# Adding the experts' rows to their output places tile by tile, and pairing two small matmuls as row tiles, in an audio tower with routed experts

## The chip, the cores and the metric

One core of a Trainium2 chip runs the whole program. Every time is in microseconds of device time from the first to the last instruction of a launch (the span), or of the whole launch as the runs measure it. TensorE is PE in the rows, its weight loads PEld; VectorE is DVE, ScalarE is ACT, GpSimd is POOL; the queue that SyncE issues DMAs from is SPq, GpSimd's is POOLq.

## The reference

64 audio clips of 20,000 samples go through seven strided convolutions with layernorm and GELU, which leave 62 tokens of 128 channels a clip, 3,968 tokens in all. A projection makes 192 channels of each. Then:

```python
h = tok(x)
h = h + attn(layernorm(h))            # linear attention within a clip, 12 heads
z = layernorm(h)
route_c = argmax(z @ Wsc + bsc)       # one of 4 "common" experts for every token
dropped = rank of the token within its expert >= 3968 / 4
route_u = argmax(z @ Wsu + bsu)       # one of 4 "unique" experts, used for dropped tokens alone
ffn_e(z) = gelu(z @ W1[e] + b1[e]) @ W2[e] + b2[e]      # 192 -> 768 -> 192, erf GELU, float32
out = h + scale_c * ffn_c[route_c](z) + dropped * scale_u * ffn_u[route_u](z)
```

## The kernel before, in words

The program is written engine by engine, with semaphores set by hand; each engine runs its instructions in the order of the code. All matmuls are float32 but for a few bf16 broadcasts.

**Tower and attention.** 32 bodies, one per pair of clips, run the convolutions (line 1131), their statistics (lines 1145 and 1160, as column and row tiles) and the attention of the pair six bodies back, as nine small stages `a0` to `a8` (PE: `attention`, line 1164). The last pairs' attention runs in a drain behind the loop. Stage 6 adds the attention to `hp` and writes the sum twice: to `h2` in SBUF, where all of h stays until the end (line 738), and to `hb`, from which the second layernorm is made (line 739). Stage 7 writes the normed row to `x2`.

**Routing.** After the last logits VectorE finds each token's expert and its place in a list that is sorted by expert and cut into tiles of 128 rows: 34 common and 28 unique tiles (`COMMON`, `UNIQUE`; 62 together). GpSimd scatters the rows of `x2` to these places in HBM (`xs_dram`, line 490, 32 indirect DMAs of 128 rows). Meanwhile SyncE loads all experts' weights (lines 415 to 421). Which tokens are dropped needs a threshold, found bit by bit in 27 steps (`next_bit` on VectorE, `count_bit` on PE, line 1266): 12 of them (`EARLY`) before the first tile, the others three to each two tiles.

**The tile loop.** For a tile t (buffers k = t % 2): SyncE loads its 128 rows (line 425); PE transposes them (`transpose`, lines 1284 and 1285: channels 0 to 127, and 128 to 191) and VectorE copies the result to `xt_ch` (`channel_major`); VectorE copies the expert's first weights to `w1_cur` (`first_weights`, lines 969 and 970: the second is 65 rows, 64 of weights and one of bias); PE's `up` makes six chunks of 128 hidden units, each from one matmul over 128 channels (line 1294) and one over 64 channels and a row of ones that meets the bias (line 1295); ScalarE's `hidden` takes the GELU in two instructions (line 606); PE's `down` adds six matmuls of 192 columns (line 1304); VectorE's `expert_rows` adds the second bias (line 982), and SyncE stores the tile (line 429). PE's order is up(t+1), transpose(t+2), down(t), and again.

**The end.** GpSimd gathers every token's common row (line 497, once the common tiles are stored, beside the unique tiles) and then its unique row (line 503, once all tiles are stored). VectorE multiplies by the weights `wm` and adds to `h2` (lines 1032 and 1040), and SyncE writes `h2` out in four parts (line 458).

Of the kernel before, what the change touches and what calls it, by code (L numbers as in the profile page):

```python
# [46 lines left out]
TRASH = [ROWS, ROWS + PAIRS * P]  # L47

# [62 lines left out]
def audio_tower(nc, xt, w0, wc, aff, projw, projb, wqkv, bq, bkv, wproj, bproj, wr, br, w1, b1, w2, b2,  # L111
                ident, center, ones, onesq, gmask, rmask, vmask, amask, valid, bmask, tri, iota, ids, select, select0, partm,
                xs_dram, yc_dram, yu_dram, out):
    with ExitStack() as ctx:
# [105 lines left out]
        h2 = sb("h2", [P, NT, C2])  # L220
        x2 = sb("x2", [P, NT, C2])
        lg = sb("lg", [P, NT, 2 * NE])
        x2_flat = x2[:].rearrange("p j n -> p (j n)")
        h2_flat = h2[:].rearrange("p j n -> p (j n)")
# [38 lines left out]
        w_load = sem("w_load")  # L263
        scattered = [sem("scattered_c"), sem("scattered_u")]
        gathered_c = sem("gathered_c")
        gathered_u = [sem(f"gathered_u{q}") for q in range(4)]
# [6 lines left out]
        down_ps = sem("down_ps")  # L273
        y_sb = sem("y_sb")
        y_store = [sem("y_store0"), sem("y_store1")]
        mixed_c = sem("mixed_c")
        mixed_u = sem("mixed_u")
        small_load = sem("small_load")
        stored = sem("stored")
# [11 lines left out]
        w1_all = take(2 * NE * 2 * FF)  # L291
        w2_all = take(2 * NE * FC * C2)
        w1_cur = [take(2 * FF).rearrange("p (c f) -> p c f", c=2) for _ in range(2)]
        hid = [take(FF).rearrange("p (f n) -> p f n", f=FC) for _ in range(2)]
        xt_tok = [take(C2) for _ in range(2)]
# [13 lines left out]
        src = sb("src", [P, 2, PAIRS], U32)  # L309
        expert = sb("expert", [P, TILES], I32)  # L310
        zrow = sb("zrow", [P, C2])

        HID_BANKS = [(0, 4), (4, FC)]
# [3 lines left out]
        EARLY = 12  # L317
        N_WLOADS = 33
        OLD = DEPTH - 1

# [47 lines left out]
        yu = w1_all[:, 0:PAIRS * C2].rearrange("p (j n) -> p j n", j=PAIRS)  # L368

        @block.sync  # L370
        def _(sp):
            for dst, src in [(id_sb[:], ident), (onesq_sb[:], onesq), (gmask_sb, gmask), (rmask_sb[:], rmask),
                             (vmask_sb[:], vmask), (ones_pp[:], ones), (center_sb, center), (amask_sb[:], amask),
                             (valid_sb[:], valid), (bmask_sb[:], bmask),
                             (tri_sb[:], tri), (iota_sb[:], iota), (ids_sb[:], ids),
# [30 lines left out]
            for c in range(0, TILES, 2):  # L406
                sp.dma_start(xs_dram[c * P:(c + 2) * P, :].rearrange("(a p) n -> p a n", p=P),
                             zrow[:].unsqueeze(1).to_broadcast([P, 2, C2])).then_inc(cleared, 16)
            with sp.Fori(0, PAIRS - 1) as i:
                sp.wait_ge(xn_ready, i + 1)  # L410
                load_pair(i + 1)


            sp.wait_ge(logits_done, 1)
            for e in range(2 * NE):
                at_e = w1_all[:, e * 2 * FF:(e + 1) * 2 * FF]
                sp.dma_start(at_e[:, 0:FF], w1[e * C2:e * C2 + P, :]).then_inc(w_load, 16)  # L417
                sp.dma_start(at_e[0:CB, FF:2 * FF], w1[e * C2 + P:(e + 1) * C2, :]).then_inc(w_load, 16)  # L418
                sp.dma_start(at_e[CB:CB + 1, FF:2 * FF], b1[e:e + 1, :]).then_inc(w_load, 16)
                sp.dma_start(w2_all[:, e * FC * C2:(e + 1) * FC * C2].rearrange("p (c n) -> p c n", c=FC),  # L420
                             w2[e * FF:(e + 1) * FF, :].rearrange("(c p) n -> p c n", p=P)).then_inc(w_load, 16)
# [5 lines left out]
            def store_tile(t, k, rows):  # L427
                rows, row = (yc_dram, t * P) if rows == "common" else (yu_dram, (t - COMMON) * P)
                sp.dma_start(rows[bass.ds(row, P), :], y_tok[k]).then_inc(y_store[k], 16)

            def steps(g, rows):
# [182 lines left out]
        def _(dve):  # L614
# [350 lines left out]
            def first_weights(t, k, free=True):  # L965
                e = dve.value_load(expert[0:1, bass.ds(t, 1)], min_val=0, max_val=2 * NE - 1)
                if free:
                    dve.wait_ge(hid_ps, 2 * t - 2)
# [455 lines left out]
```

## Time and profile before

| | |
|---|---|
| runs | 2722.99, 2720.32, 2722.82; median 2722.82 us |
| the profiled execution | 2722.51 us, span 2720.7 us |
| busy in the span | PE 2467.2, PEld 1336.1, DVE 1287.4, ACT 1301.9, POOL 175.1 us |
| mean granted TensorE clock | 0.943 of 2.4 GHz |
| last PE instruction starts | 2626.0 us |

The page gives the busy time of each engine in the span and in 40 slices of it. Two stretches differ from the rest: about 2230 to 2300 us, where PE has little to do while tokens are routed, and the end from 2627 us, where PE does nothing. In rows of the time line the first number is the start, the second the length in us; "x12" are twelve records merged; a float32 matmul leaves two records, and so do its weight loads. The record of a matmul is longer than its share of the engine, since matmuls are pipelined: what one costs is read from start to start. "64*128" behind a PE row is the part of the array that the weights take, contraction by output.

### The profile page before, as it was taken

How to read it: one execution, taken by the hardware profiler on the slowest of the kernel's cores; microseconds unless marked ns; L12 is line 12 of the kernel's file. 1: busy time of each engine (PE TensorE's matmuls, PEld its weight loads, DVE VectorE, ACT ScalarE, POOL GpSimd, SP SyncE). 2: the span in 40 equal slices, each digit the busy share in tenths (PEclk: the TensorE clock that was granted, in tenths of full speed). 3: DMA queues.
4: the chain of work that ended last, by engine and by line, in shares of the span. 5: the costliest groups of instructions: out<-in, count | busy, mean ns of one | idle time of the engine just before them, and what ended most of it. 6: DMA issues, size and time to landing. Idle time of an engine off the chain costs nothing.

```text
span 2720.7 us, 46473 instructions
## 1 busy us (share of the span) xinstructions
PE 2467.2 (91%) x14824; PEld 1336.1 (49%) x14825; DVE 1287.4 (47%) x3529; ACT 1301.9 (48%) x2015; POOL 175.1 (6%) x206
## 2 busy tenths in 40 slices
PE   3999999999999999999999999999999772989960
PEld 1444444444444444444444444444444442989960
DVE  2454444555445554445444554544554444553341
ACT  1556665555555555555555555555554210323310
POOL 2000000000000000000000000000000004042221
PEclk7999999999999999999999999999999755999985
DMA  5000000000000000000000000000000015122212
GB/s 160 6 5 9 5 5 6 5 5 5 5 5 5 5 5 5 5 7 7 5 5 5 5 5 5 5 5 5 5 0 1 1 36 156 35 77 67 65 50 64
DMA packets 59572, 58.25 MB, mean 21 GB/s; under 512 B 12136, under 2 KB 55240, under 8 KB 59408
## 3 DMA queue, kind: packets, MB, share of 16 engines
q1 hardware_dynamic: 53392, 45.19, 6.2%
q0 software_dynamic: 6144, 12.59, 1.7%
q8 instruction: 21, 0.34, 0.1%
q14 instruction: 15, 0.12, 0.0%
HBM read 36.21 MB, written 21.53 MB: 21 GB/s over the span
## 4 chain that ended last, share of the span: by engine, by line
issue 82%; PE 11%; POOL 2%; DVE 1%; SPq 1%; DMA 1%; POOLq 0%; DVEq 0%; ACT 0%
PE ps_r L1304 4%; PE ps_l L1294 2%; PE ps_l L1295 2%; PE ps_y L1294 2%; PE ps_y L1295 1%; POOL pool L503 1%; SPq L417 0%; DMA pool<-in_w 0%; PE ps_a L1268 0%; PE ps_v L1284 0%; SPq L418 0%; POOL pool L468 0%; PE ps_v L1285 0%; POOL trs L479 0%; DMA pool<-yu_dram,src 0%
## 5 line engine op out<-in xcount | busy, mean ns | idle before, releaser
L1131 PE MATMUL ps_y<-pool 128*128 128x500 f32 (+2 forms) x3262 | 1436.3, 572 | 0.0
L1131 PEld LDWEIGHTS ps_y<-pool 128*128 128x128 f32 x3262 | 563.4, 191 | 535.2 <-issue 504.7
L539 ACT ACTIVATE pool<-ps_y 128x500 f32<-128x500 f32 (+1 forms) x521 | 305.7, 587 | 898.5 <-PE ps_y L1131 898.5
L698 DVE TENSOR_TENSOR pool<-pool,ps_r 128x1000 f32<-128x1000 f32 x262 | 313.1, 1195 | 372.7 <-PE ps_r L1160 371.6
L543 ACT ACTIVATE pool<-pool,aff_sb 128x1000 f32<-128x1000 f32 (+2 forms) x330 | 332.8, 1030 | 23.7 <-DVE pool L698 23.7
L540 ACT ACTIVATE pool<-ps_y 128x500 f32<-128x500 f32 (+1 forms) x521 | 303.2, 582 | 0.0
L659 DVE TENSOR_SCALAR pool<-ps_v 128x125 f32<-128x125 f32 (+1 forms) x165 | 48.9, 312 | 375.9 <-PE ps_v L1145 374.8
L479 POOL TENSOR_TENSOR trs<-tv,mhalf 128x1 f32<-128x1 f32 x64 | 35.3, 551 | 2180.4 <-DVE tv L713 2180.4
L1160 PEld LDWEIGHTS ps_r<-pool,select_sb 32*128 32x128 bf16 x2084 | 60.5, 92 | 215.6 <-issue 161.9
L533 ACT ACTIVATE pool<-ps_l,aff_sb 128x1000 f32<-128x1000 f32 x128 | 151.4, 1183 | 7.1 <-PE ps_r L1094 6.5
L1094 PE MATMUL ps_l<-pool 20*128 20x500 f32 x512 | 145.4, 645 | 9.8 <-ACT pool L533 8.5
L533 ACT ACTIVATE pool<-ps_r,aff_sb 128x1000 f32<-128x1000 f32 x128 | 151.7, 1185 | 0.0
L1145 PEld LDWEIGHTS ps_v<-pool,onesq_sb 128*32 128x32 f32 x4168 | 108.1, 110 | 85.9 <-issue 82.1
L1094 PE MATMUL ps_r<-pool 20*128 20x500 f32 x512 | 145.4, 645 | 0.0
L1145 PE MATMUL ps_v<-pool,onesq_sb 128*32 128x125 f32 (+1 forms) x4168 | 143.9, 274 | 0.7 <-ACT pool L539 0.7
L1304 PE MATMUL ps_r<-pool 128*128 x744 | 132.1, 328 | 0.2 <-ACT pool L606 0.2
L1160 PE MATMUL ps_r<-pool,select_sb 32*128 32x125 bf16 (+1 forms) x2084 | 106.5, 218 | 22.9 <-DVE pool L679 19.7
L1304 PEld LDWEIGHTS ps_r<-pool 128*128 128x128 f32 x744 | 120.2, 191 | 1.6 <-issue 1.5
L606 ACT ACTIVATE pool<-ps_l 128x512 f32<-128x512 f32 (+1 forms) x62 | 30.4, 490 | 152.1 <-PE ps_l L1295 149.8
L606 ACT ACTIVATE pool<-ps_y 128x512 f32<-128x512 f32 (+1 forms) x62 | 30.4, 490 | 132.5 <-PE ps_y L1295 132.5
L1094 PEld LDWEIGHTS ps_l<-pool 20*128 20x128 f32 x512 | 39.1, 186 | 87.2 <-issue 63.5
L1294 PE MATMUL ps_y<-pool 128*128 128x128 f32 x372 | 74.8, 283 | 6.6 <-DVE pool L976 6.6
(248 smaller groups left out, 2543.7 us busy)
## 6 DMA issues: line engine op xcount, KB each, us to landing
pool<-in_xt SPq DMA_DIRECT2D x480, 19.5 KB
xs_dram<-zrow SPq DMA_DIRECT2D x31, 192.0 KB, 2.9
pool<-xs_dram SPq DMA_DIRECT2D x62, 96.0 KB, 1.9
pool<-in_w SPq DMA_DIRECT2D x8, 576.0 KB
yc_dram<-pool SPq DMA_DIRECT2D x34, 96.0 KB
pool<-in_w SPq DMA_DIRECT2D x8, 384.0 KB
out_dram<-h SPq DMA_DIRECT2D x8, 372.0 KB
yu_dram<-pool SPq DMA_DIRECT2D x28, 96.0 KB
```

The costliest lines, as they stand in the source:

```text
L533: nc.scalar.activation(act0[:, r:r + 3:2, :, 0:Q], banks[:, :, 0:N].rearrange("p a (b q) -> p a b q", b=2), ACT.Gelu, bias=aff_sb[:, 1, 0: ...
L539: nc.scalar.activation(sq[:, s % 4, 0:n], ps_y[:, bank, 0:n], ACT.Square).then_inc(sq_done, 1)
L540: nc.scalar.activation(ycp[:, 4 * half + s % 4, 0:n], ps_y[:, bank, 0:n], ACT.Identity).then_inc(ycopy_done, 1)
L543: return nc.scalar.activation(dst, src, ACT.Identity if layer == 7 else ACT.Gelu, bias=aff_sb[:, 1, layer:layer + 1], scale=aff_sb[:, 0, l ...
L698: tt(y, y, ps_r[:, :, 0:N], ALU.mult).then_inc(norm_done, 1)
L1094: last = mm((ps_l0, ps_r)[g // 2][:, g % 2, 0:N], w0r[p0:p0 + 2 * TAPS0, u, :], xnorm[p0:p0 + 2 * TAPS0, h, :], start=True, stop=True)
L1131: last = mm(ps_y[:, bank, at_s:at_s + n].rearrange("p (b q) -> p b q", b=2), wcv[:, TAP0[layer] + k, :], row, start=(k == 0), stop=(k == l ...
L1145: last = mm(ps_v[QUAD * j:QUAD * (j + 1), 0:w], onesq_sb[:, q, :], sq[:, j, q * w:(q + 1) * w], start=(q == 0), stop=(q == 3))
L1160: last = mm(ps_r[:, a, q * w:(q + 1) * w], select_sb[QUAD * j:QUAD * (j + 1), q, :], parts[QUAD * j:QUAD * (j + 1), 0:w].bitcast(BF16)[:, ...
L1294: mm(at_f, w1_cur[k][:, 0, f * P:(f + 1) * P], xt_ch[k][:, 0, :], start=True, stop=False)
L1295: last = mm(at_f, w1_cur[k][0:CB + 1, 1, f * P:(f + 1) * P], xt_ch[k][0:CB + 1, 1, :], start=False, stop=True)
L1304: last = mm(out_banks[k][:, 0:C2], hid[k][:, f, :], w2_all[:, bass.ds(e * (FC * C2) + f * C2, C2)], start=(f == 0), stop=(f == FC - 1))
```

## The change

1. **Tile by tile to the output.** h goes to HBM when stage 6 has made it (`store_h2`, two DMAs a pair; `h2` in SBUF is gone, and stage 0 of the next pair waits until `hb` is stored). Each scattered row carries two more numbers: the routing weight and the token's place in the output (`XW` = 194 columns); rows of no token carry a place beyond the end, which the DMAs leave out. `channel_major` copies the two to `meta_w` and `meta_id`. For each tile GpSimd fetches the base rows (of h for a common tile, of the output for a unique one) by an indirect DMA to `base_tok` (`base_rows`), VectorE makes y * weight + base (a second instruction in `expert_rows`), and GpSimd scatters the rows to the output (`put_rows`). Tile stores, the gathers, the mixing loops and the writes of `h2` at the end are gone. Before the first unique tile's base rows GpSimd waits until all common rows have landed.
2. **The unique tokens' scatter** is spread over tiles 12 to 31, one or two DMAs a tile, among the new ones.
3. **Row tiles.** Chunks of even number take channels 0 to 127 in the long matmul and 128 to 191 in the short one; chunks of odd number 64 to 191 and 0 to 63. The short ones, of 64 channels without a bias row, lie in opposite halves of the array and stand as pairs; the order is two long, two short, three times. The even chunks are in one PSUM bank, the odd ones in the other.
4. **Bias in the GELU**: ScalarE takes six activations of 128 columns a tile, with the bias as a column of `w1_cur`, in place of two; `up` signals once. `first_weights` waits for them instead of for PE, and is one copy of 1,158 columns.
5. **Weights** are laid out by the host so that an expert takes two DMAs of 4.6 KB a partition; VectorE waits for the common half ahead of the first tile, for the unique half later.
6. `EARLY` is 18 instead of 12: six more steps of the threshold come before the first tile.

```diff
+XW = C2 + 2
+WE = FF + FF // 2 + FC
...
-        EARLY = 12
+        EARLY = 18
+        PLACE_AT = 12
...
+            def store_h2(p):
+                which = att_set(p)
+                sp.wait_ge(att_sb[which], att_count(p) * ATT + 8)
+                for b in range(2):
+                    sp.dma_start(h2_dram[bass.ds(p * (2 * T6) + b * T6, T6), :],
+                                 att_sets[which]["hb"][PAD6 * b:PAD6 * b + T6, :]).then_inc(h_stored[which], 16)
...
             def steps(g):
                 for k in range(2):
-                    sp.wait_ge(xt_ps, 2 * g + (k + 1))
+                    sp.wait_ge(xt_sb, 2 * g + (k + 2))
                     load_tile((2 * g + 2 + k) * P, k)
-                    if rows[k]:
-                        sp.wait_ge(y_sb, 2 * g + (k + 2))
-                        store_tile(2 * g + (k - 1), 1 - k, rows[k])
...
+            def base_rows(t, rows):
+                pool_e.wait_ge(xt_sb, t + 2)
+                if t >= 2:
+                    pool_e.wait_ge(y_sb, t + 1)
+                nc.gpsimd.indirect_dma_start(base_tok[t % 2], None, rows, offset(ap=meta_id[:, t:t + 1], axis=0),
+                                             bounds_check=TOKENS - 1, oob_is_err=False).then_inc(base_load[t % 2], 16)
+            def put_rows(t):
+                pool_e.wait_ge(y_sb, t + 3)
+                nc.gpsimd.indirect_dma_start(out, offset(ap=meta_id[:, t:t + 1], axis=0), y_tok[t % 2], None,
+                                             bounds_check=TOKENS - 1, oob_is_err=False).then_inc(y_store[t % 2], 16)
+            for t in range(COMMON):
+                base_rows(t, h2_dram)
+                if t:
+                    put_rows(t - 1)
+                if t == PLACE_AT:
+                    pool_e.wait_ge(placed, 2)
+                if t >= PLACE_AT:
+                    turns = COMMON - 2 - PLACE_AT
+                    for j in range(min(PAIRS, PAIRS * (t - PLACE_AT) // turns), min(PAIRS, PAIRS * (t - PLACE_AT + 1) // turns)):
+                        place(1, j)
+            put_rows(COMMON - 1)
+            for k in range(2):
+                pool_e.wait_ge(y_store[k], 16 * COMMON // 2)
+            for t in range(COMMON, TILES):
+                base_rows(t, out)
+                if t > COMMON:
+                    put_rows(t - 1)
+            put_rows(TILES - 1)
...
             def hidden(t, k):
-                for c, (f0, f1) in enumerate(HID_BANKS):
+                act.wait_ge(hid_ps, t + 1)
+                for f in range(FC):
+                    last = nc.scalar.activation(hid[k][:, f, :], up_banks[k][:, f % 2, f // 2 * P:(f // 2 + 1) * P], ACT.Gelu,
+                                                bias=w1_cur[k][:, FF + FF // 2 + f:FF + FF // 2 + f + 1])
...
             def expert_rows(t, k, turn):
...
                 nc.vector.tensor_tensor(y_tok[k], out_banks[k][:, 0:C2], b2_flat[:, bass.ds(e * C2, C2)],
-                                        ALU.add).then_inc(y_sb, 1)
+                                        ALU.add).then_inc(y_sum, 1)
+                dve.wait_ge(y_sum, t + 1)
+                dve.wait_ge(base_load[k], 16 * turn + 16)
+                nc.vector.scalar_tensor_tensor(y_tok[k], y_tok[k], meta_w[:, bass.ds(t, 1)], base_tok[k],
+                                               ALU.mult, ALU.add).then_inc(y_sb, 1)
...
             def up(t, k):
-                        mm(at_f, w1_cur[k][:, 0, f * P:(f + 1) * P], xt_ch[k][:, 0, :], start=True, stop=False)
-                        last = mm(at_f, w1_cur[k][0:CB + 1, 1, f * P:(f + 1) * P], xt_ch[k][0:CB + 1, 1, :],
-                                  start=False, stop=True)
+                for m in range(FC // 2):
+                    for a in range(2):
+                        mm(up_banks[k][:, a, m * P:(m + 1) * P], w1_cur[k][:, (2 * m + a) * P:(2 * m + a + 1) * P],
+                           xt_ch[k][:, a, :], start=True, stop=False)
+                    for a in range(2):
+                        p0 = CB * (1 - a)
+                        last = mm(up_banks[k][:, a, m * P:(m + 1) * P], w1_cur[k][p0:p0 + CB, FF + m * P:FF + (m + 1) * P],
+                                  xt_ch[k][p0:p0 + CB, 1 - a, :], start=False, stop=True)
+                last.then_inc(hid_ps, 1)
```

How the built instructions stand, at the two places on which the sum rests. On PE, before, the end of an `up` and what follows it near the end of the program; line 1294 is the long matmul, 1295 the short one, 1284 and 1285 are the transposes:

```order
L1294 MATMUL ps_l<-pool 128x128
L1295 MATMUL ps_l<-pool 128x128
L1284 MATMUL ps_v<-id_sb,pool 128x128 [waits xt_sb,x_load1]
L1285 MATMUL ps_v<-id_sb,pool 64x128
L1300 TENSOR_LOAD expert
```

and the whole `up` of that tile now, where line 1313 is the long matmul, 1317 the short one, and 1303 and 1304 are the transposes:

```order
L1313 MATMUL ps_l<-pool 128x128 [waits w1_ready,xt_sb]
L1313 MATMUL ps_l<-pool 128x128
L1317 MATMUL ps_l<-pool 128x128 x2
L1313 MATMUL ps_l<-pool 128x128 x2
L1317 MATMUL ps_l<-pool 128x128 x2
L1313 MATMUL ps_l<-pool 128x128 x2
L1317 MATMUL ps_l<-pool 128x128 x2
L1303 MATMUL ps_v<-id_sb,pool 128x128 [waits xt_sb,x_load1]
L1304 MATMUL ps_v<-id_sb,pool 128x128
```

Long and short matmuls took turns one by one, six of each, and now stand two and two, the last pair right ahead of the transposes. On POOL, all indirect DMAs behind the first 32 before:

```order
L490 DMA xs_dram<-x,dest 16128x192 [waits placed]
L490 DMA xs_dram<-x,dest 16128x192 x31
L497 DMA x<-yc_dram,src 128x192 [waits y_store1,y_store0,scattered_u]
L497 DMA x<-yc_dram,src 128x192 x31
L503 DMA pool<-yu_dram,src 128x192 [waits y_store1,y_store0]
L503 DMA pool<-yu_dram,src 128x192 x31
```

and now, at tiles 12 to 14, where the unique tokens' scatter (line 485) begins between base rows (493) and put rows (498):

```order
L493 DMA pool<-h_dram,meta_id 128x192 [waits y_sb,xt_sb]
L498 DMA out_dram<-pool,meta_id 3968x192 [waits y_sb]
L485 DMA xs_dram<-x,dest 16128x194 [waits placed]
L493 DMA pool<-h_dram,meta_id 128x192 [waits y_sb,xt_sb]
L498 DMA out_dram<-pool,meta_id 3968x192 [waits y_sb]
L485 DMA xs_dram<-x,dest 16128x194 x2
```

Three bursts of 32 became a chain in which every tile has a fetch and a scatter, each behind a wait on VectorE.

## Rows read from the trace of the kernel before

**Rows 1.** Busy time per stretch: us, then PE, PEld, DVE, ACT, POOL, clock, DMA share, GB/s.

```profile
68.00:2200.00 2132.00, 2091.23 (x12256) 991.60 (x12254) 1054.08 (x2764) 1183.66 (x1833) 33.63 (x61) 0.98 0.02 5
2440.00:2480.00 40.00, 40.00 (x316) 40.00 (x315) 15.27 (x41) 12.98 (x20) 8.85 (x9) 1.00 0.21 64
```

**Rows 2.** Chain that ended last, tile loop: start, length, what.

```profile
2326.32 2.21 PE ps_r L1304 x12
2369.10 2.21 PE ps_r L1304 x12
2414.07 1.95 PE ps_r L1304 x12
2617.77 1.95 PE ps_r L1304 x12
```

**Rows 3.** Time line of PE within one tile: start, length, line, what.

```profile
2566.21 0.38 PE L1294 MATMUL ps_l<-pool 128*128 128x128 f32 x2
2566.43 0.39 PE L1295 MATMUL ps_l<-pool 65*128 65x128 f32 x2
2568.89 0.27 PE L1284 MATMUL ps_v<-id_sb,pool 128*128 128x128 f32 x1
```

**Rows 4.** Time line from the last tile to the end.

```profile
2626.45 0.36 DVE L982 TENSOR_TENSOR pool<-ps_r,b_sb 128x192 f32<-128x192 f32 x1 [1.59 <-PE ps_r L1304]
2647.06 60.91 SPq L458 DMA_DIRECT2D out_dram<-h  x8
2673.88 4.09 DVE L1040 SCALAR_TENSOR_TENSOR h<-pool,wm,h  x8 [5.81 <-DMA pool<-yu_dram,src]
```

**Rows 5.** Time line of PE in the tower, around matmuls over 64 rows.

```profile
1018.28 0.91 PE L1184 MATMUL ps_a<-pool 64*128 64x384 f32 x2
1019.12 2.78 PE L1131 MATMUL ps_y<-pool 128*128 128x500 f32 x6
1042.01 0.59 PE L1198 MATMUL ps_a<-pool 64*128 64x192 f32 x2
1042.53 1.11 PE L1131 MATMUL ps_y<-pool 128*128 128x500 f32 x2
```

**Rows 6.** The same, around four matmuls in four row tiles.

```profile
1025.24 0.69 PE L1094 MATMUL ps_l<-pool 20*128 20x500 f32 x2
1025.26 0.69 PE L1094 MATMUL ps_r<-pool 20*128 20x500 f32 x2
1026.30 1.10 PE L1131 MATMUL ps_y<-pool 128*128 128x500 f32 x2
```

**Rows 7.** POOL's time line in the first scatter; indirect DMAs, us from issue to landing.

```profile
2296.28 0.96 POOL L490 DMA_INDIRECT xs_dram<-x,dest  x1 [0.30 <-issue]
2297.55 0.96 POOL L490 DMA_INDIRECT xs_dram<-x,dest  x1 [0.30 <-issue]
...
xs_dram<-x,dest POOLq DMA_INDIRECT x64, 2.3
pool<-yu_dram,src POOLq DMA_INDIRECT x32, 3.7
```

**Rows 8.** A wait of DVE ahead of the threshold; two of its steps on PE.

```profile
DVE pool L960 <- DMA pool<-in_w: 14.3, 1, 14.3
...
2273.38 0.59 PE L1268 MATMUL ps_a<-cnt,ones_pp 128*128 128x4 f32 x2 [26.33 <-DVE cnt L917]
2275.48 0.59 PE L1268 MATMUL ps_a<-cnt,ones_pp 128*128 128x4 f32 x2 [1.51 <-DVE cnt L917]
```

**Rows 9.** Time line of ACT and DVE: today's GELU, a smaller activation, first weights' copy.

```profile
2563.35 0.60 ACT L606 ACTIVATE pool<-ps_y 128x512 f32<-128x512 f32 x1 [3.57 <-PE ps_y L1295]
2562.72 0.56 DVE L969 COPY pool<-pool 128x768 f32 x1 [0.59 <-issue]
...
2226.92 0.28 ACT L522 ACTIVATE pool<-ps_l 128x128 f32<-128x128 f32 x1 [9.31 <-PE ps_l L1194]
```

**Rows 10.** Time line of DVE in the drain: the write of h that goes.

```profile
2229.38 0.36 DVE L738 TENSOR_TENSOR h<-ps_l,pool 128x192 f32<-128x192 f32 x1 [4.67 <-PE ps_l L1198]
```

More of the change, by code:

```diff
@@ L410, in _ @@
+            with sp.Fori(0, DEPTH + 1) as i:
                 sp.wait_ge(xn_ready, i + 1)
                 load_pair(i + 1)
+            with sp.Fori(0, PAIRS - DEPTH - 2) as p:
+                sp.wait_ge(xn_ready, p + (DEPTH + 2))
+                load_pair(p + (DEPTH + 2))
+                store_h2(p)
+            for p in (PAIRS - DEPTH - 2, PAIRS - DEPTH - 1):
+                store_h2(p)
+            for what, k in drain_order():
+                if what == "att" and k[1] == 6:
+                    store_h2(k[0])
@@ L414, in _ @@
             sp.wait_ge(logits_done, 1)
+            for q in range(2):
+                sp.wait_ge(h_stored[q], 32 * N_ATT[q] + 16)
             for e in range(2 * NE):
[L416 to L419, printed above, removed]
@@ L424, in load_tile, with steps @@
             def load_tile(row, k):
                 sp.dma_start(xt_tok[k], xs_dram[bass.ds(row, P), :]).then_inc(x_load[k], 16)
[L427 to L431, printed above, removed]
+            def steps(g):
                 for k in range(2):
-                    sp.wait_ge(xt_ps, 2 * g + (k + 1))
+                    sp.wait_ge(xt_sb, 2 * g + (k + 2))
@@ L441, in _ @@
                 load_tile(k * P, k)
-            steps(0, (None, "common"))
-            with sp.Fori(0, half - 2) as g:
-                steps(g + 1, ("common", "common"))
+            with sp.Fori(0, half - 1) as g:
+                steps(g)
             sp.wait_ge(scattered[1], 16 * PAIRS)
-            steps(half - 1, ("common", "common"))
-            steps(half, ("common", "unique"))
-            with sp.Fori(0, UNIQUE // 2 - 2) as g:
-                steps(g + (half + 1), ("unique", "unique"))
-            for t in range(TILES - 3, TILES):
-                sp.wait_ge(y_sb, t + 3)
-                store_tile(t, t % 2, "unique")
-            for q in range(4):
-                sp.wait_ge(mixed_u, (q + 1) * 8)
-                for b in range(2):
-                    sp.dma_start(out[8 * q:8 * q + 8, b, :, :].rearrange("j t n -> t j n"),
-                                 h2[PAD6 * b:PAD6 * b + T6, 8 * q:8 * q + 8, :]).then_inc(stored, 16)
-            sp.wait_ge(stored, 16 * 8)
+            with sp.Fori(0, UNIQUE // 2) as g:
+                steps(g + (half - 1))
         XLOADS = RES0 + 1
@@ L627, in _ @@
                 nc.vector.memset(spare(), 0.0).then_inc(att_sb[q], 1)
+            for q in range(2):
+                nc.vector.memset(spare(), 0.0).then_inc(h_stored[q], 16)
+            nc.vector.tensor_copy(x2[:, :, C2 + 1], rows_sb[:])
             nc.vector.tensor_copy(select_sb[:], select_f)
@@ L887, in token_rows @@
                 then(nc.vector.tensor_reduce(row(22), mat(16).rearrange("p e j -> p j e"), AX_X, ALU.add))
-                then(nc.vector.tensor_copy(src[:, u, :], row(20)))
                 then(nc.vector.tensor_scalar(row(22), row(22), -1.0, 1.0, ALU.mult, ALU.add))
@@ L1018, in _ @@
             two_tiles(done + 2, lambda: expert_tiles(BITS + 3), lambda: tile_experts(1), lambda: token_rows(1))
-            with dve.Fori(0, TILES // 2 - 2 - done - 3) as g:
+            with dve.Fori(0, half - 2 - done - 3) as g:
                 two_tiles(g + (done + 3))
+            dve.wait_ge(w_load[1], 16 * 2 * NE)
+            with dve.Fori(0, TILES // 2 - half) as g:
+                two_tiles(g + (half - 2))
             first_weights(TILES - 1, 1)
```

154 lines of the change are left out of this document (68 added, 86 removed).

## The prediction, made before the changed kernel ran

> **What bounds the kernel now.** I read the busy time by stretch first [rows 1]. In the tower, 68 to 2200 us, PE is busy 2091 of 2132 us; in the tile loop it is busy for the whole of its 40 us, VectorE for 15.3 and ScalarE for 13.0 of them. The change leaves the tower's matmuls alone, so I go to the tile loop and what lies behind it. In the chain that ended last [rows 2] every tile has one row of its six down matmuls. From 2414.07 to 2617.77 there are 42 tiles, 4.85 us each. Between 2326.32 and 2369.10, where three steps of the threshold lie in every two tiles, eight tiles take 5.35 each. Within a tile [rows 3] a matmul of 128 columns costs 0.22 us from start to start, whether over 128 or 65 rows: twelve are 2.68, the transposes 0.22 (2568.89 to the next block at 2569.11), the down block 1.95, together 4.85. So a tile is PE's streaming time and nothing else. Behind the last tile [rows 4], VectorE's last row ends at 2626.81; mixing goes on until 2677.97, the output DMAs are issued until 2707.97, and the span ends at 2720.7. These 93.9 us have no PE at all.
>
> **The end.** All of the 93.9 us goes: the last tile needs one more VectorE instruction, which at the mixing row's rate is 4.09 / 8 = 0.5 us [rows 4], one scatter on POOL, 1.27 us from start to start [rows 7], and its landing, 2.3 us for the scatters and 3.7 for the gathers of before. That is 4.1 to 5.5; I take 5 with semaphores. **Gain 88.9.** The earlier gathers were hidden beside tiles, so their removal is worth nothing.
>
> **The pairs.** Six short matmuls become three pairs. What happens when a pair shares the array no row of the tile loop shows; the nearest rows are in the tower. Four matmuls of 500 columns in four row tiles start within 0.02 us of each other and take 1026.30 - 1025.24 = 1.06 us together [rows 6], where one alone streams 0.325 * 500 / 192 = 0.85 (0.325 is a sixth of the down block). So row tiles do overlap, and the group pays 0.21 extra. The same extra stands at single matmuls over 64 rows between full ones [rows 5]: 192 columns take 1042.53 - 1042.01 = 0.52 instead of 0.325, 384 columns 1019.12 - 1018.28 = 0.84 instead of 0.65. Both are 0.19 to 0.20 over: the price of a block whose two edges change the shape of the array. The 65-row matmuls of before have no such edge [rows 3], since they fill the array as 128 rows do.
>
> The Trainium skill, "TensorEngine Tiling (Array Packing)", section Tiling Modes, has a rule that speaks against the change: changing the tiling mode, as against changing the tile, drains TensorE. By that rule the trace's 0.2 us is what each change of shape costs, and the rows agree.
>
> Per tile: three pairs instead of six matmuls save 3 * 0.223 = 0.67. The shapes now run full, pair, full, pair, full, pair, full: six changes, each two half-edges, 6 * 0.2 = 1.2. Net **+0.53 a tile, 5.38 in place of 4.85; 62 tiles, +33 us.** Bounds: pairs that overlap at no price give -0.67 a tile (-41.5 in all), changes at full price without overlap +1.2 (+74). I take both effects from rows 5 and 6, since both are float32 rows at the same full clock in tight sequence.
>
> **What lies beside the tile.** ScalarE: six activations of 128 columns, at 0.28 each, are 1.7 us against 0.60 for the first of today's two [rows 9]. They end before the down block that precedes VectorE's next copy of weights, so the new wait of `first_weights` for them ends first. That copy, 0.56 * 1158 / 768 = 0.84, replaces two of 0.56. VectorE uses 1.85 us a tile now [rows 1] and gets about 1 more, of 5.38. POOL gets two indirect DMAs a tile, 2.5 us, and in tiles 12 to 31 another 1.6, together 3.6 * 1.27 = 4.6 [rows 7]: under 5.38. The round trip that matters is from one tile's result to the result two tiles later: scatter 1.27, up to two of the unique scatter 2.5, fetch 1.27, landing 3.7, two VectorE instructions 0.9: 9.6 us against 10.8 for two tiles. Queued behind a late fetch would be VectorE's next weights, and behind them PE. It is covered, by 1.2 us at the tightest. Stores of h and the loads by SyncE have a whole body or two tiles of cover: nothing.
>
> **Threshold steps.** Three steps cost two tiles 1.0 us [rows 2]. Six steps leave the tiles: **-2.1.** In front they cost 6 * 2.1 = 12.6 us on VectorE [rows 8], where it now waits 14.3 us for weights that it need not have yet; POOL's first scatter goes on until 2298.5 anyway [rows 7]. Nothing there.
>
> **Small terms.** The wait of the first unique fetch for the last common scatter: 1.27 + 3.7 + 1.27 + 3.7 + 0.5 = 10.4 us for a step that has 5.4, with about a tile of slack on PE. And VectorE has about 0.5 us more a tile where it sets the pace already (seven tiles from 2369.10 to 2414.07 take 6.4 each [rows 2]). Together **+4** (0 to 9). The second write of h in the drain, 0.28 us from its start to that of the next instruction [rows 10] for some four pairs, and one DMA and two small VectorE instructions more at the start, cancel: nothing.
>
> **Sum.** -88.9 + 33 - 2.1 + 4 = -54. The profiled execution took 2722.5 us (span 2720.7), 0.3 below the median of the runs, so **2668.** Bounds of this case alone: edges of 0.19 to 0.22 and small terms of 0 to 9 give 2660 to 2685.
>
> **Rivals.**
> - *Pairs at no price.* Tile 4.18. For it: four tiles do overlap [rows 6]. Against it: the 0.2 stands at every change of shape in rows 5 and 6. -88.9 - 41.5 - 2.1 + 4 is -128.5; but POOL's 4.6 in tiles 12 to 31 then binds, 20 * 0.4 = 8: 2602. Chance 0.08. The Trainium skill, on the same page, section Overview, gives up to twice the speed for a contraction of 64 or less, which alone would be this rival; no row here shows a change of shape without its price.
> - *Half the price,* because weights of a pair load into the half that is done: edges of 0.1, tile 4.78, -88.9 - 4 - 2.1 + 4: 2631. Chance 0.07.
> - *No overlap of pairs,* since both of a pair follow straight on each other with records of high and low passes: tile 6.05, 2668 + 41.5 = 2710. Against it, the equal starts in rows 6. Chance 0.08.
> - *Slower: the fetch paces the loop.* A fetch between scatters in one queue has no row before. The gain without the tile term is 87 us, so it is gone when a tile takes 4.85 + 87 / 62 = 6.25, a round trip of 12.5. Mine is 9.6. If a fetch lands in 7.5 us, twice the row's 3.7, it is 13.4, a tile 6.7, +115: 2750. The place is VectorE's last instruction of each tile, waiting for the base rows. Chance 0.05.
>
> **How the numbers follow.** My case has 0.72. A measurement of this kernel tells some 0.2% (5 us) from no change. Only the last rival lies above; faster 0.94, same 0.01, slower 0.05. The range leaves out the first and the last rival (0.13) and reaches from half the price to no overlap: 2630 to 2710.
>
> **What would show it.** Right: PE starts the down blocks 5.4 us apart in the quiet tiles; the two of a pair start together, with 0.42 from a pair's start to the next long matmul and 0.65 for two long ones; after the last tile some 5 us; PE full in the tile loop. Wrong: tiles at 4.2 (no price), at 6 with pairs one behind the other, or VectorE waiting for base rows by more than a microsecond in most tiles, with PE idle behind it; or an end longer than 8 us.

## The result, and the profile of the changed kernel

The changed kernel takes 2674.72 us (median of 4 runs, 2673.95 to 2675.94), the kernel before 2722.4 beside it (2720.32 to 2722.99): ratio 0.9827, 95% interval 0.9812 to 0.9842. The forecast was 2668.0 with a range of 2630 to 2710, and faster with a chance of 0.94. The profiled execution took 2673.95 us with a span of 2672.2, against 2722.51 and 2720.7 before: 48.5 us less, where the sum of the forecast had 54.

I cut both spans at the same two places: VectorE's first routing row (the tower is over) and VectorE's last row (the last tile is over).

| stretch | before | after | measured | forecast |
|---|---|---|---|---|
| start to first routing row | 2234.53 | 2239.89 | +5.4 | 0 |
| first routing row to VectorE's last row | 392.3 | 423.8 | +31.5 | +34.9 (33 - 2.1 + 4) |
| from there to the end of the span | 93.9 | 8.5 | -85.4 | -88.9 |

The page's busy times, and the same stretch of the tile loop as in [rows 1]:

```profile
PE 2508.8 (94%) x14824; PEld 1327.5 (50%) x14825; DVE 1266.7 (47%) x3495; ACT 1343.8 (50%) x2263; POOL 252.1 (9%) x267
```

```profile
2440.00:2480.00 40.00, 40.00 (x290) 34.33 (x290) 15.98 (x45) 16.72 (x46) 28.93 (x28) 1.00 0.29 87
2560.00:2600.00 40.00, 40.00 (x290) 34.30 (x288) 16.06 (x45) 16.71 (x46) 16.48 (x15) 1.00 0.18 50
```

PE is still busy for all 40 us at full clock, so the tile is still PE's. It does 290 matmul records where it did 316: the tile has become longer. POOL has gone from 8.85 us to 28.93 while it places the unique rows, and to 16.48 later. The chain that ended last has the new tile (rows 2 were the old one):

```profile
2531.44 1.95 PE ps_r L1326 x12
...
2653.68 1.95 PE ps_r L1326 x12
2658.62 4.11 PE ps_r L1326 x24
```

23 tiles lie between 2531.44 and 2653.68, **5.315 us each** where 4.85 stood. One tile on PE's time line, from its twelve up matmuls to its down block (L1313 are two long matmuls, L1317 a pair; compare [rows 3]):

```profile
2597.01 0.61 PE L1313 MATMUL ps_l<-pool 128*128 128x128 f32 x4
2597.54 0.49 PE L1317 MATMUL ps_l<-pool 64*128 64x128 f32 x4
2597.96 0.71 PE L1313 MATMUL ps_l<-pool 128*128 128x128 f32 x4
2598.61 0.49 PE L1317 MATMUL ps_l<-pool 64*128 64x128 f32 x4
2599.03 0.71 PE L1313 MATMUL ps_l<-pool 128*128 128x128 f32 x4
2599.67 0.49 PE L1317 MATMUL ps_l<-pool 64*128 64x128 f32 x4
2600.09 0.33 PE L1303 MATMUL ps_v<-id_sb,pool 128*128 128x128 f32 x1
2600.26 0.27 PE L1304 MATMUL ps_v<-id_sb,pool 128*128 128x128 f32 x1
2600.37 2.12 PE L1326 MATMUL ps_r<-pool 128*128 x12
```

From a pair's start to the next long block 0.42 us, from a long block that stands between pairs to its pair 0.64 to 0.65: both as the forecast named them. The records of a pair's two matmuls start 0.01 us apart. The end, on VectorE and POOL (compare [rows 4]):

```profile
2663.26 0.42 DVE L1010 SCALAR_TENSOR_TENSOR pool<-pool,meta_w 128x192 f32<-128x192 f32 x1
2664.51 1.01 POOL L498 DMA_INDIRECT out_dram<-pool,meta_id  x1 [0.92 <-DVE pool L1010]
```

VectorE ends at 2663.68 and the last scatter's instruction at 2665.52, but the span at 2672.2: 6.7 us later, where the forecast had left 2.3 for a landing.

Inside the 31.5 us: the quiet tile's 0.465 us times 62 is 28.8. The six tiles that still hold threshold steps take 5.91 each (2322.21 to 2357.68), 3.6 us over six quiet ones; before, ten such tiles took 5.38 each (2315.27 to 2369.10), 5.3 over: -1.7. The rest, +4.4, is the forecast's "small terms", and its largest piece is seen: from one down block to the next across the hand-over to the unique tiles 7.73 us, 2.4 over a quiet tile, with PE waiting for the load of the first unique tile.

```profile
2501.83 2.12 PE L1326 MATMUL ps_r<-pool 128*128 x12
2508.59 0.33 PE L1303 MATMUL ps_v<-id_sb,pool 128*128 128x128 f32 x1 [1.65 <-DMA pool<-xs_dram]
2509.56 2.21 PE L1326 MATMUL ps_r<-pool 128*128 x12 [0.53 <-issue]
```

This is one execution, and a lucky one here. In two kernels below (marker, wait on SyncE) whose code up to VectorE's last row is the same, this stretch takes 428.3 us, 4.5 more; 3.9 of them lie in five tiles between 2366 and 2408 us, where the granted clock differs (last section). By those two the "small terms" are about +8.

### The profile page after: what moved, and what is told of

Its sections match the earlier page's. It is cut to its first block and busy times, and to the rows that moved or that the text cites. A ratio compares the mean times of both kernels' runs of the same rounds, so it can differ in the third digit from the quotient of the medians.

```text
span 2672.2 us, 46728 instructions
## 1 busy us (share of the span) xinstructions
PE 2508.8 (94%) x14824; PEld 1327.5 (50%) x14825; DVE 1266.7 (47%) x3495; ACT 1343.8 (50%) x2263; POOL 252.1 (9%) x267
## 5 line engine op out<-in xcount | busy, mean ns | idle before, releaser
L628 ACT ACTIVATE pool<-ps_l,pool 128x128 f32<-128x128 f32 x186 | 51.3, 375 | 148.4 <-PE ps_l L1317 148.4
L628 ACT ACTIVATE pool<-ps_y,pool 128x128 f32<-128x128 f32 x186 | 51.3, 375 | 126.5 <-PE ps_y L1317 126.5
L498 POOL DMA_INDIRECT out_dram<-pool,meta_id x62 | 74.5, 1201 | 144.1 <-DVE pool L1010 138.2
```

The costliest lines, as they stand in the source:

```text
L498: nc.gpsimd.indirect_dma_start(out, offset(ap=meta_id[:, t:t + 1], axis=0), y_tok[t % 2], None, bounds_check=TOKENS - 1, oob_is_err=False) ...
L628: last = nc.scalar.activation(hid[k][:, f, :], up_banks[k][:, f % 2, f // 2 * P:(f // 2 + 1) * P], ACT.Gelu, bias=w1_cur[k][:, FF + FF // ...
```

## The experiments

The theory going in: PE paces the tile; a change of the array's shape costs PE 0.19 us and the two of a pair overlap fully; the unforeseen 5 us in front are the clock's, and the unforeseen 3.5 us at the end are POOL's. The main rival: something beside PE (the fetch of base rows, the scatter, six GELUs) sets the 5.3.

### The pairing undone, all else kept

```diff
-WE = FF + FF // 2 + FC
+WE = 2 * FF + FC
...
-                        p0 = CB * (1 - a)
-                        last = mm(up_banks[k][:, a, m * P:(m + 1) * P], w1_cur[k][p0:p0 + CB, FF + m * P:FF + (m + 1) * P],
-                                  xt_ch[k][p0:p0 + CB, 1 - a, :], start=False, stop=True)
+                        at = FF + (2 * m + a) * P
+                        last = mm(up_banks[k][:, a, m * P:(m + 1) * P], w1_cur[k][:, at:at + P],
+                                  xt_ch[k][:, 1 - a, :], start=False, stop=True)
...
```

> The pairing alone is undone: the small products run over all 128 rows with zero rows in the weights, so that no block of the tile changes the array's shape; all else of the change stays. Theory (PE paces the tile; three pairs save 0.67 us and six changes of shape cost 1.13): a quiet tile falls from 5.315 to 4.85 us, -0.465 * 62 = -28.8, less some 3 us where POOL's 3.8 indirect DMAs of 1.33 us a tile (5.05) then bind in the 18 tiles that place the second expert's rows, and 1 us for VectorE's wider copy of weights: 2646 to 2652. Rival (the new fetch, scatter or six GELUs set the 5.3): quiet tiles stay at 5.2 to 5.4, PE shows 0.4 us of idle a tile, 2670 to 2677.

Measured: 2651.64 us (2648.53 to 2653.52), ratio to the kernel before 0.9736 (0.972 to 0.9753). Its time line of PE:

```profile
2592.25 2.12 PE L1326 MATMUL ps_r<-pool 128*128 x12
2594.21 0.61 PE L1313 MATMUL ps_y<-pool 128*128 128x128 f32 x4
2594.65 0.61 PE L1317 MATMUL ps_y<-pool 128*128 128x128 f32 x4
2595.10 0.61 PE L1313 MATMUL ps_y<-pool 128*128 128x128 f32 x4
...
2597.10 2.12 PE L1326 MATMUL ps_r<-pool 128*128 x12
```

4.85 us from down block to down block, and 0.445 for any two matmuls: with the fetch, the scatter and the six GELUs all in place the tile is the old one to the hundredth. The rival falls. So the pairing costs 23 us by the medians, not the 28.8 that its tiles hold: with the faster tile POOL paces the placing (between 2406 and 2486 us it has no pause longer than 0.31 us), the last placed rows come later than PE needs them, and the hand-over takes 10.95 and 6.45 us instead of 7.73 and 5.41. The gain of the change lies nearly all in what it does to the end.

### Fewer changes of shape, the same twelve matmuls

Four changes: the middle pair goes ahead of its long matmuls (`part` 0 is the two long ones, 1 the pair).

```diff
                 for m in range(FC // 2):
-                    for a in range(2):
...
+                    for part in ((0, 1), (1, 0))[m % 2]:
+                        for a in range(2):
...
+                            first, end = part == (m % 2), part != (m % 2)
```

> The second of the three pairs is moved ahead of its two long matmuls (long, pair, pair, long, long, pair): four changes of shape in a tile instead of six, the same twelve matmuls. Theory (a change costs 0.19 us): quiet tile 5.315 - 2 * 0.19 = 4.94 us, 62 * -0.38 = -23.5 us: 2651 to 2656. Rival 1 (the extra belongs to each pair, whatever stands beside it): 5.3 and 2673 to 2677. Rival 2 (something beside PE paces): the same numbers, but with PE idle in the tile.

Two changes, which takes four banks for one tile's products (`up_at` is where product f lies; `long` and `pair` issue the matmuls of the change, `start` as given):

```diff
+                if not isinstance(t, int) or t:
+                    pe.wait_ge(hid_sb, t)
...
+            return (ps_l0, ps_y)[f % 4 // 2][:, f % 2, f // 4 * P:(f // 4 + 1) * P]
...
+                for f in range(4):
+                    long(f, True)
+                pair(0, False)
+                pair(1, False)
+                pair(2, True)
+                long(4, False)
+                last = long(5, False)
```

> One set of four banks for the up products of every tile, so that four long matmuls, three pairs and two long matmuls can follow each other: two changes of shape in a tile. In return up(t) waits for the GELUs of t-1. Theory: 5.315 - 4 * 0.19 = 4.56 us a quiet tile; the GELUs end 1.8 us after the up products against 2.2 us of transposes and down block, so their wait costs nothing; POOL's 5.05 us binds in 18 tiles (+9): 62 * -0.755 + 9 = -38, 2637 (2630 to 2645). Rival 1 (the extra belongs to each pair): 5.3, 2673 to 2677. Rival 2 (the wait for the GELUs ends last): tiles of 4.9 or more with PE waiting for ScalarE.

Measured: 2647.81 us (2643.98 to 2650.84; ratio 0.9721, 0.9705 to 0.9738) with four changes, 2639.65 (2637.78 to 2641.72; ratio 0.9691, 0.9675 to 0.9707) with two. PE's time line with four, then with two:

```profile
2595.83 0.61 PE L1318 MATMUL ps_l<-pool 128*128 128x128 f32 x4
2596.37 0.72 PE L1321 MATMUL ps_l<-pool 64*128 64x128 f32 x8
2597.01 1.16 PE L1318 MATMUL ps_l<-pool 128*128 128x128 f32 x8
2598.10 0.49 PE L1321 MATMUL ps_l<-pool 64*128 64x128 f32 x4
2598.53 0.33 PE L1303 MATMUL ps_v<-id_sb,pool 128*128 128x128 f32 x1
```

```profile
2594.48 2.12 PE L1338 MATMUL ps_r<-pool 128*128 x12
2596.43 0.61 PE L1317 MATMUL ps_l<-pool 128*128 128x128 f32 x4
2596.88 0.61 PE L1317 MATMUL ps_y<-pool 128*128 128x128 f32 x4
2597.42 0.49 PE L1322 MATMUL ps_l<-pool 64*128 64x128 f32 x4
2597.74 0.39 PE L1322 MATMUL ps_y<-pool 64*128 64x128 f32 x4
2597.97 0.39 PE L1322 MATMUL ps_l<-pool 64*128 64x128 f32 x4
2598.29 0.71 PE L1317 MATMUL ps_l<-pool 128*128 128x128 f32 x4
...
2599.05 2.12 PE L1338 MATMUL ps_r<-pool 128*128 x12
```

The quiet tile is 4.92 us (23 tiles from 2515.32 to 2628.48) and 4.57. The three kernels with pairs lie close to one line, and that line, carried on to no change at all, gives 4.19, where the forecast's saving gives 4.18:

| changes of shape in a tile | tile, us | against the same work without a price (4.85 - 0.67 = 4.18) | per change |
|---|---|---|---|
| 0 (full rows) | 4.85 | pairs not used | |
| 2 | 4.57 | +0.39 | 0.20 |
| 4 | 4.92 | +0.74 | 0.19 |
| 6 (the change) | 5.315 | +1.14 | 0.19 |

The middle pair of the kernel with two changes stands between pairs on both sides and takes 2597.97 - 2597.74 = 0.23 us, half of the 0.445 of two matmuls in turn: the two overlap fully, and the price is at the changes alone, not at the pair. Each change puts some 0.1 us on the block ahead of it and 0.1 on the block behind: a pair takes 0.23 with no change beside it, 0.32 with one and 0.42 with two, two long matmuls 0.445, 0.53 to 0.54 and 0.64. The Trainium skill, "TensorEngine Tiling (Array Packing)", section Tiling Modes, says that a change of the tiling mode drains TensorE, while a change of tile within the mode does not; the runs agree, with 0.19 to 0.20 us for the one and nothing for the other.

The time with four changes is 3 us below its range, which was reckoned from the change's 2674.7. Between the two profiled executions 3.2 us lie in the tower (first routing row at 2239.89, here 2236.72; more on that below); what the medians owe to it no trace shows. With two, 12 tiles from 2422.98 to 2482.39 lose 4.6 us to POOL, and the hand-over takes 11.45 and 7.35 us, 9.7 lost: the gain of the tiles is 46, of the time 35.

### The fetch doubled

```diff
-                nc.gpsimd.indirect_dma_start(base_tok[t % 2], None, rows, offset(ap=meta_id[:, t:t + 1], axis=0),
-                                             bounds_check=TOKENS - 1, oob_is_err=False).then_inc(base_load[t % 2], 16)
+                for to in (second[t % 2], base_tok[t % 2]):
+                    nc.gpsimd.indirect_dma_start(to, None, rows, offset(ap=meta_id[:, t:t + 1], axis=0),
+                                                 bounds_check=TOKENS - 1, oob_is_err=False).then_inc(base_load[t % 2], 16)
...
-                dve.wait_ge(base_load[k], 16 * turn + 16)
+                dve.wait_ge(base_load[k], 32 * turn + 32)
```

> The changed kernel, with each fetch of base rows preceded by a second one of the same rows into a spare tile, and VectorE waiting for both: one more indirect DMA of 1.33 us a tile on POOL, ahead of the one that counts. Theory (PE paces; the fetch is covered): quiet tiles stay at 5.32 us, POOL needing 3 * 1.33 = 4.0; in the 18 tiles that place rows POOL needs 4.8 * 1.33 = 6.4, +19, and the hand-over some 5 more: 2698 (2688 to 2708). Rival (the fetch is at the edge of pacing every tile): quiet tiles of 5.8 and more, VectorE waiting for base rows in each, 62 * 0.5 and up on top: 2720 or more.

Measured: 2698.38 us (2697.36 to 2699.12), ratio to the kernel before 0.9914 (0.9898 to 0.9931). Busy time per stretch, first while unique rows are placed, then in quiet tiles; and VectorE's waits from 2440 to 2540 and from 2540 to 2680:

```profile
2450.00:2500.00 50.00, 43.85 (x304) 36.30 (x303) 15.95 (x48) 18.41 (x52) 38.71 (x38) 1.00 0.29 89
2600.00:2650.00 50.00, 50.00 (x358) 43.41 (x356) 19.32 (x58) 22.22 (x64) 31.18 (x29) 1.00 0.14 36
```

```profile
DVE pool L1012 <- DMA pool<-h_dram,meta_id: 46.8, 14, 4.3
```

```profile
DVE pool L1012 <- DMA pool<-out_dram,meta_id: 3.5, 1, 3.5
```

In quiet tiles PE stays full and the tile at 5.315: a fetch may come 1.3 us later there at no cost. While rows are placed, POOL has no idle time left, the fetch is late in 14 tiles by 46.8 us in all, and PE loses 6 of 50 us: the 38 indirect DMAs there follow each other by 1.32 us, with no pause longer than 0.31. So the mechanism of the "slower" rival exists, with POOL as the limit, and the changed kernel is just short of it. How long a fetch takes to land no row of this trace shows. The time lies in the expected range partly by luck: 4.2 of the 24 us over the change are a longer closing of POOL behind the last tile, which the expectation left out (next experiment).

### The end: a late landing, or POOL's own closing

A marker behind POOL's last wait, and, in a second kernel, the same wait on SyncE instead:

```diff
             for k in range(2):
                 pool_e.wait_ge(y_store[k], 16 * TILES // 2)
+            nc.gpsimd.memset(trs[:], 0.0)
```

> One small memset on POOL behind its wait for the last scatter to the output, to show when that wait ends. After the last scatter instruction ends the span goes on for 6.7 us. Theory (closing work of POOL behind its last indirect DMA): the memset starts 1 to 2.5 us after the scatter ends and the span ends some 5 us later. Rival (the last landing is slow): the memset starts 5 to 6.5 us after the scatter ends and the span ends with it. Time within 2 us of 2674.7 by both.

```diff
             put_rows(TILES - 1)
-            for k in range(2):
-                pool_e.wait_ge(y_store[k], 16 * TILES // 2)
...
+            for k in range(2):
+                sp.wait_ge(y_store[k], 16 * TILES // 2)
```

> The changed kernel, with the last wait for the scatters to the output put on SyncE instead of POOL, so that POOL's program ends with its last scatter. After that scatter's instruction ended the span went on for 6.7 us, of which 2.2 were the wait for its landing. Theory (the closing 5.3 us are POOL's own, behind its last instruction): they now lie beside the landing, and the span ends 5.2 to 5.7 us after the last scatter's instruction. Rival (the closing follows the last event of any engine): the span still ends 6.5 us or more after it. About 2673 to 2675 by both; the trace decides.

Measured: 2675.76 us with the marker (span 2674.0), 2674.54 with the wait on SyncE (span 2672.8). POOL's time line of each:

```profile
2666.33 1.01 POOL L498 DMA_INDIRECT out_dram<-pool,meta_id  x1 [0.92 <-DVE pool L1011]
2668.57 0.10 POOL L527 MEMSET trs<- 128x1 f32 x1 [1.24 <-DMA out_dram<-pool,meta_id]
```

```profile
2666.45 1.01 POOL L500 DMA_INDIRECT out_dram<-pool,meta_id  x1 [0.92 <-DVE pool L1010]
```

The landing is ordinary: the marker starts 1.2 us after the scatter's instruction ends. Then POOL closes, and the span ends 5.3 us after the marker. With the wait moved, POOL has nothing behind its scatter, and the span ends 5.3 us after that (2667.46 to 2672.8) instead of 6.7. Both readings say closing work of POOL's program of 5.3 us, which starts when its last instruction is done. The profile names it, in the view of the kernel's closing line for POOL: a DRAIN, here of the change, of the doubled fetch and of the kernel before (length in ns three times, then its start in us):

```profile
L117 POOLq DRAIN  x1: 5057/5057/5057, 2666.9 to 2666.9; - x1
...
L117 POOLq DRAIN  x1: 9222/9222/9222, 2687.5 to 2687.5; - x1
...
L114 POOLq DRAIN  x1: 23177/23177/23177, 2654.4 to 2654.4; - x1
```

Its length is not fixed: 5.06 to 5.38 us behind the last wait in the seven traces with 188 indirect DMAs that keep this wait on POOL, 9.22 with the 250 of the doubled fetch. In the kernel before (128) it begins while the gathers are still issued and ends 7.9 us after the last one's instruction (2669.61 to 2677.53), hidden beside the output DMAs. What sets its length was not tried.

### The hand-over to the unique tiles

The unique rows placed two tiles earlier, in the changed kernel and in the one with two changes of shape:

```diff
-                    turns = COMMON - 2 - PLACE_AT
+                    turns = COMMON - 4 - PLACE_AT
```

> The changed kernel, with its unique rows placed by two tiles earlier (four indirect DMAs a tile over 16 tiles in place of 3.8 over 18). Theory (at the hand-over to the unique tiles PE waits for the load of the first unique tile, and that for the last placed rows): the 7.73 us from down block to down block at the hand-over falls to 5.3 to 5.7; POOL's 4 * 1.33 = 5.32 us a tile just fits the tile, so nothing is lost before; about 2672. Rival (the load waits for something else): the hand-over stays at 7.3 or more, about 2675. One time cannot tell 2 us; the trace is to decide.

> Four banks and two changes of shape a tile (the kernel measured at 2639.65), with the unique rows placed two tiles earlier. There the hand-over took 11.45 and 7.35 us for two tiles of 4.57 (9.7 lost), and the placing stretch lost some 5. Theory (POOL paces the placing stretch): the hand-over falls to 4.6 to 5.5 a tile, but four DMAs a tile (5.32 us) in 16 tiles lose 12 in place of 5: 2637 (2632 to 2642). Rival (POOL has slack there): no tile before the hand-over is longer than now and the whole 9.7 comes back: 2630.

The recorded texts count the tiles wrongly. By the code the 32 DMAs of the unique rows go to `turns` = 34 - 2 - 12 = 20 tiles in the change, 18 here and 19 with one tile earlier: 3.6, 3.8 and 3.7 indirect DMAs a tile, not 3.8, 4 and 3.9.

Measured: 2671.66 us for the first (one run), 2637.14 (2636.99 to 2637.57; ratio 0.969, 0.9674 to 0.9706) for the second. Down blocks of the first across the hand-over:

```profile
2501.73 2.12 PE L1326 MATMUL ps_r<-pool 128*128 x12
2507.05 2.12 PE L1326 MATMUL ps_r<-pool 128*128 x12
2512.36 2.12 PE L1326 MATMUL ps_r<-pool 128*128 x12
```

7.73 us have become 5.32, and no tile before it is longer: the 2.4 us were the last placed rows. In the second kernel the two tiles at the hand-over take 5.78 and 4.57 and lose 1.2 us in place of 9.7, but the 14 tiles before, from 2414.12 to 2485.93, take 5.13 each and lose 7.8 in place of 4.6. POOL starts 52 indirect DMAs in these 71.8 us, 1.38 each, with no pause longer than 0.31: it paces there, and the rival (slack) falls.

### The tower's end

> The kernel before, unchanged, for a second profile of its drain. The tower of the changed kernel ended between 2235.26 and 2239.92 us (first routing row on VectorE) in nine profiles of the same tower, with granted clocks of 0.61 to 0.77 in 2130 to 2160 us; that of the kernel before at 2234.53. Theory (of the 5.4 us between the first two profiles most is the clock): a second profile of before lies between 2233 and 2238. Rival (the drain of the change is longer by its own work): it lies at 2234.5 again and the change's best, 2235.3, is an outlier.

Measured: 2723.14 us, first routing row at 2234.84. That is the rival's number by itself: both profiles of the kernel before end the tower alike, and at the same granted clock. But the run beside it (below) ended the changed tower at 2232.88, earlier than both. The same tower, in ten kernels whose code differs only behind it, ended at:

| kernel | POOL's 50th row, us | first routing row, us | between | granted clock, 2090 to 2230 us |
|---|---|---|---|---|
| the change | 2017.94 | 2239.89 | 221.95 | 0.59 |
| two changes, early | 2017.76 | 2239.92 | 222.15 | 0.59 |
| doubled fetch | 2017.71 | 2237.29 | 219.58 | 0.62 |
| early | 2017.12 | 2235.26 | 218.15 | 0.63 |
| four changes | 2018.11 | 2236.72 | 218.61 | 0.63 |
| two changes | 2018.07 | 2236.70 | 218.63 | 0.63 |
| marker | 2018.51 | 2237.19 | 218.68 | 0.63 |
| full rows | 2018.46 | 2237.14 | 218.68 | 0.64 |
| wait on SyncE | 2018.66 | 2237.29 | 218.63 | 0.64 |
| all together | 2017.18 | 2232.88 | 215.69 | 0.66 |
| before, twice | 2016.76, 2016.98 | 2234.53, 2234.84 | 217.77, 217.86 | 0.64, 0.64 |

Up to POOL's 50th row of the tower the ten lie at 2017.12 to 2018.66 us and the two of before at 2016.76 and 2016.98, so 0.1 to 1.9 us come in front. The rest is in the drain. From 2000 to 2090 us the granted clock is 1.00 (2.4 GHz) with PE busy 87 to 90 of 90 us; from there on PE has gaps (25.3 to 28.2 of 40 us busy to 2130), and the clock is 0.50 (1.2 GHz) for more or less of each stretch. Busy time per stretch, of before, of the change and of the last kernel (PE, PEld, DVE, ACT, POOL, granted clock, DMA share, GB/s):

```profile
2130.00:2160.00 30.00, 24.00 (x125) 16.00 (x124) 15.34 (x54) 6.60 (x18) 1.65 (x3) 0.76 0.00 1
2160.00:2190.00 30.00, 25.21 (x84) 15.76 (x84) 13.80 (x47) 6.64 (x18) 1.65 (x3) 0.56 0.00 0
```

```profile
2130.00:2160.00 30.00, 26.85 (x114) 17.65 (x114) 11.91 (x41) 6.77 (x17) 1.10 (x2) 0.61 0.02 4
2160.00:2190.00 30.00, 27.27 (x84) 16.17 (x84) 13.71 (x45) 6.44 (x19) 1.65 (x3) 0.50 0.02 6
```

```profile
2130.00:2160.00 30.00, 24.54 (x128) 16.51 (x126) 14.42 (x51) 7.43 (x19) 1.65 (x3) 0.77 0.02 4
2160.00:2190.00 30.00, 25.32 (x84) 15.72 (x84) 13.60 (x46) 6.64 (x18) 1.65 (x3) 0.56 0.02 6
2190.00:2235.00 45.00, 34.06 (x112) 20.52 (x112) 17.07 (x64) 5.93 (x17) 2.21 (x4) 0.58 0.03 8
```

The drain is the longer the lower its granted clock: 222 us at 0.59, 218.2 to 218.7 at 0.63 and 0.64, 215.7 at 0.66. The stores of h are in all ten. Of the 5.4 us between the first two profiles 1.2 lie in front of the 50th row. Of the 4.2 behind it some 3.3 go with the clock of this one execution (221.95 against the 218.6 to 218.7 of the same tower at 0.64); the other 0.8 to 0.9 stand between the change and the kernel before at the same clock. Whether these and the 1.2 belong to the change itself (a write of h less, a wait for its store more) stays open.

### What the runs point to, together

Four banks with two changes of shape, unique rows placed one tile earlier (`COMMON - 3 - PLACE_AT`), the last wait on SyncE.

> What the runs so far point to, together: four banks with two changes of shape a tile, the unique rows placed one tile earlier than in the change (3.9 indirect DMAs a tile over 17 tiles), and the last wait on SyncE. Theory: between the two kernels that placed them as before (2639.65) and two tiles earlier (2637.14), less 1.3 us of the closing: 2635 to 2638 - about 2636. Rival (the hand-over comes back in full, since the rows of the last placed DMA again land after the first unique load is due): 2638 to 2641.

Measured: 2633.22 us (2625.78 to 2633.95 in five runs), ratio to the kernel before 0.9668 (0.9654 to 0.9681). It beats both kernels: 41.5 us under the change. The five runs lie at 2626 and at 2633.5, the two about as far apart as the ends of the tower above; the profiled one is of the lower, with the tower's end at 2232.88. Without the tower, from the first routing row to the end of its span, it takes 392.2 us, the kernel with unique rows two tiles earlier 395.4: 1.5 of the 3.2 lie behind VectorE's last row (the closing), 1.7 ahead of it (the placing): 4.2 us are lost in the 14 tiles before the hand-over and 3.0 at it (7.53 and 4.66), 7.2 in place of 9.0, so the rival is right by a part. The median is 2 us below the expected stretch of 2635 to 2638; the tower's end alone moves it by more.

## Why the prediction was right, and where it was off

- **What bounds the tile** ("a tile is PE's streaming time and nothing else"): right, before and after. PE is full in both stretches above, the tile returns to 4.85 when the pairing alone is undone, and a fetch that comes 1.3 us later changes no quiet tile.
- **The pairs** (5.38 a tile, +33 us): right in mechanism, a little too dear. Saving 0.67 and six changes hold; a change is 0.19 and not 0.2, the tile 5.315, the term +28.8. Of the rivals, "no price" and "half the price" would need 4.18 and 4.78, "no overlap" 6.05. The rule of the Trainium skill that the prediction set against the change ("TensorEngine Tiling (Array Packing)", Tiling Modes) holds in these runs: the pairs alone lose 0.465 us a tile.
- **The end** (93.9 us become 5): the gain is there, but the step "its landing, 2.3 us ... I take 5" left out POOL's closing: 8.5, 3.5 us worse (3.9, since the 5 also held VectorE's new row, 0.42 us, which the table counts to the stretch before). The limit that the forecast had set itself, an end longer than 8 us, was passed by this. The term is -85.4.
- **Start and drain** ("cancel: nothing"): off by 5.4 us, the largest miss. The step that failed is in the main not a cost but the belief that an unchanged tower ends at an unchanged time; its end wanders by 7 us between kernels with the same tower. Some 2 us of the 5.4 are not the clock's in the drain, and their cause is open.
- **Threshold steps** (-2.1): -1.7; a tile with steps is now 0.60 over the quiet one and not 0.5, so the fewer steps give back less. Without the first of the six (6.20 us, begun while the granted clock was still 0.50) it is 0.54. In front of the tiles they were hidden, as forecast: the last of the 18 ended at 2302.4 us and the rows of the first tile arrived at 2307.8.
- **Small terms** (+4): +4.4 in this execution, about +8 in the two others of the same code, inside the forecast's 0 to 9. The hand-over to the unique tiles was named, but with the wrong wait: what ended last was not the first unique fetch behind the last common scatter but the load of the first unique tile behind the last placed row. The fetch's part was 0.4 us (VectorE waits 2.2 us for base rows, once).
- **What lies beside the tile**: six GELUs took 1.65 us (1.7 forecast), VectorE's copy 0.76 (0.84), an indirect DMA on POOL mostly 1.26 to 1.35 from start to start, 1.37 on average without pauses while rows are placed (1.27), a fetch 2.5 to 2.7 to land in the traces that show it: full rows, four changes, marker (3.7). VectorE waits for base rows nowhere else. The doubled fetch shows how near this came: POOL's 3.6 DMAs a tile are 4.9 us of 5.315 while rows are placed.

Errors of +5.4 (start and drain), +3.5 (end), +0.4 (steps), +0.4 (small terms) and -4.2 (pairs) make the 5.5 us between the sum and the spans. The pairs' -4.2 hide nearly half of what was missed, and the late tower stands beside a lucky tile loop: that the total came so near is in part luck. The prediction's own bounds of 2660 to 2685 should end at 2681 (edges of 0.22 give +40, small terms +9, on -88.9 - 2.1); the measured 2674.7 lies inside either way.

## What to carry to other kernels

A change of the array's shape is paid per change and not per matmul, so group the matmuls by shape before asking whether a pair is worth it: the same pairs lost 0.465 us a tile with six changes and won 0.28 with two. When a tile becomes shorter, look at once at the engine that was next: with two changes of shape POOL's time per indirect DMA took back a quarter of the tiles' gain (11 of 46 us), while rows were placed and at the hand-over. And compare stretches, not spans, where a part of the kernel runs under a changing clock.

## What the runs showed of the hardware that was not expected

- POOL closes with a DRAIN, which ends the span when its last work is an indirect DMA: the span ends 5.3 us after POOL's last instruction (2668.67 to 2674.0 with the marker, 2667.46 to 2672.8 without a wait), while the data had landed 1.2 us after the scatter. With 250 indirect DMAs in place of 188 the DRAIN takes 9.22 us and not 5.06 to 5.38. In the kernel before it was hidden beside the output DMAs.
- The price of a change of shape lies half ahead of the change and half behind it, 0.1 us each: two long matmuls take 0.445 us between full ones, 0.53 to 0.54 with a pair on one side and 0.64 between two pairs; a pair takes 0.23 between pairs, 0.32 with long matmuls on one side and 0.42 between them.
- The drain of the same tower varies by 6.5 us with the granted clock (215.69 to 222.15), and so does a second place: from 2368.41 to 2406.17, where PE waits for VectorE and has gaps, five tiles took 37.8 us in the changed kernel, and 41.7 (2366.38 to 2408.05) with the marker, whose code there is the same; the mean granted clock there is 0.91 in the first and 0.80 in the second. What decides which clock a run gets there was not tried.
